# Splitting the second input chunk over both load queues, cutting the rope table in three, and reordering the last vector steps of a two-layer block

## The chip, the cores and the metric

The program runs on 8 NeuronCores of one Trainium2 chip. Every core runs the same instructions on its own data. The metric is device time in microseconds (us) of the slowest of the eight cores, so a core that comes out early does nothing for it.

## The reference

The input is x of 2 sequences, 1024 positions, 128 features. Two layers follow one another:

```
xn = layernorm(x)
s  = rope_attention(xn)                # softmax((rope(xn Wq) rope(xn Wk)^T) / sqrt(128)) (xn Wv) Wo
g  = silu(fp4_ffn(xn))                 # blockwise rounded x and weights; silu(gate) * up, down
x  = x + s * g
xn = layernorm(x)
s  = layernorm(xn + fast_weight_attention(xn)) * ln_g + ln_b     # 16 heads of 64, batch axis = sequences
g  = silu(moe_ffn(xn))                 # 4 experts, 2 of them used, gelu
out = x + s * g
```

Each core computes the output of one block of 128 positions of both sequences. The first attention's keys need all 1024 positions, so every core normalises and transposes the whole of x.

## The kernel before

The program is written engine by engine, with semaphores set and waited for by hand: the order of the source is the order of each engine's queue. The five streams are SyncE (SP), which only issues transfers, GpSimd (POOL), ScalarE (ACT), VectorE (DVE) and TensorE (PE).

**The loads.** Transfers are issued in two queues, SP's and ACT's, and a queue's transfers are taken up in the order in which they are issued. The input x comes in four chunks of 256 positions (256 KB each, 2 KB for each of 128 partitions). Chunk 0 is divided: its upper 64 partitions come in SP's queue, the others in ACT's. Chunks 1 and 3 are in SP's queue, chunk 2 in ACT's. Behind the chunks stand in SP's queue `WGU` (gate and up weights, 384 KB), the second half of the rope table, `WD`, and the weights of the second layer; in ACT's queue `WA` (384 KB, the six 128x128 matrices of the first attention) and the first half of the rope table (512 KB). DVE waits for the first half of the table before the rotated queries (L593) and the keys of chunks 0 and 1 (L610), and for the second half before the keys of chunks 2 and 3.

**The start.** For each chunk DVE takes the statistics of four tiles (L507, L516, L521), POOL the power -1/2 (L272), DVE the negated mean (`nmr`, L526). In DVE's order the statistics of chunk 1 come ahead of the normalising of chunk 0 (L549 to L551). ACT (L335) and for two tiles DVE (L529) normalise, PE transposes (L950), ACT copies the transposed chunk (L340), and PE makes the keys (L955). PE's order is: 36 products of the identity with itself (L937, their result is not used), transposes of chunk 0, 5 identity products, the product of two matrices of `WA` (L960), the queries (L963), 5 identity products, transposes of chunk 1, 5 identity products, transposes of chunk 2, keys of chunks 0 and 1 (L955), transposes of chunk 3. L960 waits for `WA`.

**The end.** PE's last products (L1152) give the second attention's output, sequence 0 and then sequence 1. DVE then adds the residual (`attended`, L880), takes statistics (`statistic2`, L883; `moments2`, L886; `variance2`, L889), POOL makes the power -1/2 (L314), DVE centres and scales (`centred`, L892) and writes the result (`result`, L896), after which SP issues the output of that sequence (L251). The products with the gate (`gscale`, L902; `gbias`, L905 and L909; both lie in the buffer QP) cover both sequences and stand between these steps.

Of the kernel before, what the change touches and what calls it, by code (L numbers as in the profile page):

```python
# [7 lines left out]
P = 128  # L8
SEQS, SEQ, D = 2, 1024, 128
BLOCKS = SEQ // P  # L10
HALF = SEQ // 2
# [18 lines left out]
def recurrent_d2_kernel(nc, x, w_attn0, w_gate_up, w_down, rope, w_qkvb, w_o, rows, w1, b1, w2, b2, out):  # L30
    fp32 = mybir.dt.float32
    ALU = mybir.AluOpType
# [9 lines left out]
    with ctx:  # L42
        def sb(name, shape, dt=fp32):
            return ctx.enter_context(nc.sbuf_tensor(name, shape, dt))
# [4 lines left out]
        def sem(name):  # L49
            return ctx.enter_context(nc.semaphore(name))  # L50
# [8 lines left out]
        ROPE = XN_ROPE[:, 2 * SEQ:4 * SEQ].rearrange("p (m s) -> p m s", m=2)  # L59
# [13 lines left out]
        ROWS = sb("ROWS", [P, 2 * D + EXPERTS])  # L73
# [74 lines left out]
        gm = sb("gm", [P, SEQS, D])  # L148
        gscale, gbias = QP[:, 1, 0, :, :], QP[:, 1, 1, :, :]
# [27 lines left out]

        x_in = [sem(f"x_in{n}") for n in range(CHUNKS)]
        wgu_in, wd_in, wa_in = sem("wgu_in"), sem("wd_in"), sem("wa_in")
        rope_in = [sem(f"rope_in{h}") for h in range(2)]  # L180
        wb_in, w1_in, b1_in, w2_in = sem("wb_in"), sem("w1_in"), sem("b1_in"), sem("w2_in")
        wo_in, b2_in, rows_in = sem("wo_in"), sem("b2_in"), sem("rows_in")
        ident_zeroed, const_ready = sem("ident_zeroed"), sem("const_ready")
# [40 lines left out]
        def by_seq(ap):  # L224
            return ap.rearrange("p (t k) -> p t k", t=SEQS)
# [5 lines left out]
        def load_x(queue, n, rows):  # L231
            queue.dma_start(X[rows, 2 * n:2 * n + 2, :, :], x[rows, 2 * n:2 * n + 2, :, :]).then_inc(x_in[n], 16)

        @block.sync
        def _(sp):
            load_x(sp, 0, slice(0, P // 2))
            load_x(sp, 1, slice(0, P))
            load_x(sp, 3, slice(0, P))
            sp.dma_start(WGU_ALL[:, :].rearrange("p (n c k) -> p n c k", n=2, c=3), w_gate_up).then_inc(wgu_in, 16)
            sp.dma_start(ROPE[:, :, HALF:SEQ], rope[:, :, HALF:SEQ]).then_inc(rope_in[1], 16)  # L240
            sp.dma_start(WD[:, :], w_down).then_inc(wd_in, 16)
            sp.dma_start(WB[:, :], w_qkvb).then_inc(wb_in, 16)
            sp.dma_start(W1[:, :].rearrange("p (e f) -> p e f", e=EXPERTS), w1.rearrange("e d f -> d e f")).then_inc(w1_in, 16)
            sp.dma_start(ROWS[:, :], rows).then_inc(rows_in, 16)
            sp.dma_start(B1[:, :], b1).then_inc(b1_in, 16)
            sp.dma_start(B2[:, :], b2).then_inc(b2_in, 16)
            sp.dma_start(W2[:, :, :], w2.rearrange("e (c p) d -> p (e c) d", p=P)).then_inc(w2_in, 16)
            sp.dma_start(WO[:, :, :], w_o).then_inc(wo_in, 16)
            for t in range(SEQS):
                sp.wait_ge(out_ready, t + 1)  # L250
                sp.dma_start(out[:, t, :], OUT[:, t, :]).then_inc(out_sent, 16)  # L251
            sp.wait_ge(out_sent, 16 * SEQS)
# [69 lines left out]
        def _(act):  # L322
            sc = nc.scalar
            load_x(act, 0, slice(P // 2, P))
            load_x(act, 2, slice(0, P))
            act.dma_start(WA[:, :, :], w_attn0).then_inc(wa_in, 16)
            act.dma_start(ROPE[:, :, 0:HALF], rope[:, :, 0:HALF]).then_inc(rope_in[0], 16)
            act.wait_ge(const_ready, 1)
            sc.activation(table[:, :], minus_half[:, 0:1], ACT.Exp)

# [157 lines left out]
        def _(dve):  # L488
            v = nc.vector
            steps = [0]  # L490

            def mark(ins):
                steps[0] += 1
                ins.then_inc(dve_step, 1)
                return steps[0]

            def need(step):
                dve.wait_ge(dve_step, step)
# [7 lines left out]
            def one_statistic(col):  # L506
                return v.bn_stats(st[:, col, :], X[:, col // 2, col % 2, :])  # L507

            def statistics(n):
                dve.wait_ge(x_in[n], (32, 16, 16, 16)[n])  # L510
                return [mark(one_statistic(col)) for col in range(4 * n, 4 * n + 4)]

            def moments(n, steps):
# [32 lines left out]
            def rounded(q, a, e):  # L546
                return v.scalar_tensor_tensor(a, q[4][:, e], 1.5 * STEP, a, ALU.max, ALU.subtract)

            spread(0, moments(0, statistics(0)))  # L549
            k = moments(1, statistics(1))  # L550
            normalise(0)  # L551
            spread(1, k)
# [21 lines left out]
            dve.wait_ge(x_sized, 1)  # L574
            k = mark(rounded(q_x, a, e))
            s3 = moments(3, statistics(3))
            normalise(2)
            spread(3, s3)
# [25 lines left out]
            def chunk(n):  # L604
                return slice(2 * n * P, 2 * n * P + 2 * P)

            def roped(n, table, dst):
                dve.wait_ge(k_done, n + 1)
                dve.wait_ge(rope_in[n // 2], 16)
                return v.tensor_tensor(dst[:, :, chunk(n)], by_seq(K_SLOTS[n]),  # L610
                                       ROPE[:, table, chunk(n)].unsqueeze(1).broadcast_to([P, SEQS, 2 * P]), ALU.mult)

            def cosine(n):
                roped(n, 0, KC).then_inc(kc_ready, 1)

            def sine(n):
                roped(n, 1, KS).then_inc(ks_ready, 1)
# [172 lines left out]
            kb = mark(v.tensor_scalar(sig[:, :, :], tb[:, :, :], 0.5, 0.5, ALU.mult, ALU.add))  # L790
# [64 lines left out]
            for half in range(2):  # L855
                cols = slice(half * 512, half * 512 + 512)
# [21 lines left out]
            def attended(t):  # L878
                dve.wait_ge(wo_done, t + 1)
                return mark(v.tensor_tensor(y1[:, t, :], WO_SLOTS[t], x1n[:, t, :], ALU.add))  # L880

            def statistic2(t):
                return mark(v.bn_stats(st2[:, t, :], y1[:, t, :]))  # L883

            def moments2(t):
                return mark(v.bn_aggr(mv2[:, t, :], st2[:, t, :]))  # L886

            def variance2(t):
                v.tensor_scalar(ve2[:, t:t + 1], mv2[:, t, 1:2], EPS, None, ALU.add).then_inc(var2_ready, 1)  # L889

            def centred(t):
                return mark(v.scalar_tensor_tensor(yn[:, t, :], y1[:, t, :], mv2[:, t, 0:1], gscale[:, t, :], ALU.subtract, ALU.mult))  # L892

            def result(t):
                dve.wait_ge(rstd2_ready, t + 1)
                v.scalar_tensor_tensor(OUT[:, t, :], yn[:, t, :], rstd2[:, t:t + 1], gbias[:, t, :], ALU.mult, ALU.add).then_inc(out_ready, 1)  # L896

            dve.wait_ge(moe_tanh, 1)
            kg = mark(v.scalar_tensor_tensor(gm[:, :, :], tm[:, :, :], 1.0, mo[:, 1, :, :], ALU.add, ALU.mult))
            ky = attended(0)  # L900
            need(kg)
            kg = mark(v.tensor_tensor(gscale[:, :, :], gm[:, :, :], ROWS[:, 0:D].unsqueeze(1).broadcast_to([P, SEQS, D]), ALU.mult))  # L902
            need(ky)
            ky = statistic2(0)
            kb = mark(v.tensor_tensor(gbias[:, :, :], gm[:, :, :], ROWS[:, D:2 * D].unsqueeze(1).broadcast_to([P, SEQS, D]), ALU.mult))  # L905
            need(ky)
            ky = moments2(0)
            need(kb)
            kb = mark(v.tensor_tensor(gbias[:, :, :], gbias[:, :, :], x1[:, :, :], ALU.add))  # L909
            need(ky)  # L910
            variance2(0)
            need(kg)
            kc = centred(0)
            ky = attended(1)
            need(ky)
            ky = statistic2(1)
            need(kc)
            need(kb)
            result(0)
            need(ky)  # L920
            need(moments2(1))
            variance2(1)
            need(centred(1))
            result(1)


# [304 lines left out]
```

## Time and profile before

| what | value |
|---|---|
| median of 3 runs | 80.29 us (80.24 to 80.77) |
| the profiled execution | 80.27 us |
| its span on the slowest core (core 5) | 78.5 us |
| spans of the eight cores | 75.6 to 78.5 us |
| busy on core 5: PE, DVE, ACT, POOL | 67.6, 60.7, 42.1, 23.4 us |
| bytes moved on a core | 7.62 MB |

The span runs from the first to the last instruction of a core; 1.8 us of the time lie around it. All times of the trace are counted from the start of the core's span. "Landing" is the moment at which a transfer's semaphore is full, counted from the start of its issue.

### The profile page before, as it was taken

How to read it: one execution, taken by the hardware profiler on the slowest of the kernel's cores; microseconds unless marked ns; L12 is line 12 of the kernel's file. 1: busy time of each engine (PE TensorE's matmuls, PEld its weight loads, DVE VectorE, ACT ScalarE, POOL GpSimd, SP SyncE). 2: the span in 40 equal slices, each digit the busy share in tenths (PEclk: the TensorE clock that was granted, in tenths of full speed). 3: DMA queues.
4: the chain of work that ended last, by engine and by line, in shares of the span. 5: the costliest groups of instructions: out<-in, count | busy, mean ns of one | idle time of the engine just before them, and what ended most of it. 6: DMA issues, size and time to landing. Idle time of an engine off the chain costs nothing.

```text
span 78.5 us, 1128 instructions; the slowest of 8 cores (75.6 to 78.5 us)
## 1 busy us (share of the span) xinstructions
PE 67.6 (86%) x366; PEld 50.5 (64%) x366; DVE 60.7 (77%) x185; ACT 42.1 (54%) x91; POOL 23.4 (30%) x30
## 2 busy tenths in 40 slices
PE   2997039999999999989998999999999999999500
PEld 2996029884543555788974444555799999999400
DVE  0024199999799999998946166989999999987960
ACT  0340048899700646998250899899755453537000
POOL 4005013799208221000022000917998000000230
PEclk9999995599999999999999999999999999999995
DMA  0888899999899991000000000000000000000011
GB/s 0 132 64 70 306 374 298 333 359 252 240 304 359 316 315 71 4 0 0 0 0 0 0 0 0 0 0 0 8 0 0 0 0 0 0 8 4 0 33 33
DMA packets 3502, 7.62 MB, mean 97 GB/s; under 512 B 420, under 2 KB 936, under 8 KB 3368
## 3 DMA queue, kind: packets, MB, share of 16 engines
q1 hardware_dynamic: 2856, 6.23, 29.0%
q10 hardware_dynamic: 640, 1.31, 5.6%
q8 instruction: 3, 0.05, 0.3%
q14 instruction: 3, 0.02, 0.1%
HBM read 7.41 MB, written 0.13 MB: 96 GB/s over the span
## 4 chain that ended last, share of the span: by engine, by line
DVE 44%; PE 25%; DMA 10%; ACT 9%; issue 5%; POOLq 1%; SPq 1%; POOL 1%; DVEq 0%
DMA X<-in_x 10%; PE R L1070 7%; DVE dots L766 5%; DVE fs L762 4%; DVE KCS L610 3%; DVE smax L640 3%; DVE WB L769 3%; PE HH L937 3%; PE R L950 3%; DVE mo L861 2%; PE HH L1032 2%; PE HH L1070 2%; PE HH L963 2%; ACT XN_ROPE L335 2%; DVE KCS L758 2%
## 5 line engine op out<-in xcount | busy, mean ns | idle before, releaser
L305 POOL TENSOR_TENSOR PRT<-KCS 128x1024 f32<-128x1024 f32 x4 | 9.4, 2361 | 7.9 <-DVE KCS L758 7.9
L937 PE MATMUL HH<-ident 128*128 128x128 f32 x51 | 8.7, 339 | 1.5 <-POOL ident L262 1.5
L507 DVE BATCH_NORM_STATS2 st<-X 128x6 f32<-128x128 f32 x16 | 3.7, 279 | 8.2 <-DMA X<-in_x 8.2
L1131 PEld LDWEIGHTS R<-W,hT 128*128 128x128 f32 x64 | 8.9, 191 | 0.9 <-ACT hT L474 0.4
L1131 PE MATMUL R<-W,hT 128*128 128x128 f32 x64 | 9.3, 276 | 0.0
L335 ACT ACTIVATE XN_ROPE<-X,nmr,rstd 128x128 f32<-128x128 f32 x14 | 5.9, 483 | 6.3 <-DVE nmr L526 6.3
L937 PEld LDWEIGHTS HH<-ident 128*128 128x128 f32 x51 | 8.0, 181 | 1.8 <-POOL ident L262 1.5
L474 ACT ACTIVATE hT<-HH,B 128x256 f32<-128x256 f32 x14 | 6.4, 474 | 4.2 <-PE HH L1121 4.2
L1121 PE MATMUL HH<-x1T,W 128*128 128x256 f32 x28 | 8.1, 384 | 0.0
L1070 PE MATMUL R<-WB,x1T 128*128 128x512 f32 x16 | 7.5, 597 | 0.5 <-ACT x1T L416 0.5
L272 POOL TENSOR_TENSOR rstd<-ve,minus_half 128x4 f32<-128x4 f32 x4 | 4.3, 1067 | 10.5 <-DVE ve L521 10.5
L950 PE MATMUL R<-ident,XN_ROPE 128*128 128x128 f32 x16 | 3.1, 290 | 3.7 <-DVE XN_ROPE L529 3.6
L758 DVE SCALAR_TENSOR_TENSOR KCS<-R,XN_ROPE 128x1024 f32<-128x1024 f32 x3 | 3.7, 1225 | 3.0 <-ACT XN_ROPE L448 3.0
L314 POOL TENSOR_TENSOR rstd<-ve,minus_half 128x1 f32<-128x1 f32 x2 | 1.2, 588 | 14.4 <-DVE ve L889 14.4
L1070 PEld LDWEIGHTS R<-WB,x1T 128*128 128x128 f32 x16 | 2.9, 190 | 3.8 <-issue 3.8
L950 PEld LDWEIGHTS R<-ident,XN_ROPE 128*128 128x128 f32 x16 | 2.0, 140 | 5.1 <-DVE XN_ROPE L529 3.9
L1121 PEld LDWEIGHTS HH<-x1T,W 128*128 128x128 f32 x28 | 4.4, 191 | 0.9 <-issue 0.5
L300 POOL TENSOR_TENSOR rstd<-ve,minus_half 128x1 f32<-128x1 f32 x2 | 1.1, 561 | 12.4 <-DVE ve L734 12.4
L762 DVE TENSOR_REDUCE fs<-KCS 128x16 f32<-128x1024 f32 x4 | 4.8, 1213 | 0.0
L766 DVE TENSOR_REDUCE dots<-PRT 128x16 f32<-128x1024 f32 x4 | 4.7, 1200 | 0.0
L448 ACT ACTIVATE XN_ROPE<-XN_ROPE 128x1024 f32<-128x1024 f32 x4 | 4.2, 1055 | 0.1
L444 ACT ACTIVATE XN_ROPE<-R 128x1024 f32<-128x1024 f32 x3 | 3.1, 1020 | 2.1 <-PE R L1070 2.1
(225 smaller groups left out, 156.5 us busy)
## 6 DMA issues: line engine op xcount, KB each, us to landing
WB<-in_w_qkvb SPq DMA_DIRECT2D x1, 1546.0 KB, 16.7
W<-in_w SPq DMA_DIRECT2D x1, 1024.0 KB, 19.4
X<-in_x SPq DMA_DIRECT2D x2, 256.0 KB, 8.5
XN_ROPE<-in_rope ACTq DMA_DIRECT2D x1, 512.0 KB, 13.5
XN_ROPE<-in_rope SPq DMA_DIRECT2D x1, 512.0 KB, 13.8
WO<-in_w_o SPq DMA_DIRECT2D x1, 512.0 KB, 17.8
WA<-in_w_attn ACTq DMA_DIRECT2D x1, 384.0 KB, 9.7
WGU<-in_w_gate_up SPq DMA_DIRECT2D x1, 384.0 KB, 11.5
```

Source lines behind the costliest of these rows:

```text
L272: gp.tensor_tensor(rstd[:, cols], ve[:, cols], minus_half[:, :], ALU.pow).then_inc(rstd_ready, 1)
L305: gp.tensor_tensor(PD[:, n, :], F[:, f0, :], F[:, f1, :], ALU.mult).then_inc(prod_ready, 1)
L335: sc.activation(XN[:, i, t, :], X[:, i, t, :], ACT.Identity, bias=nmr[:, col:col + 1], scale=rstd[:, col:col + 1]).then_inc(xn_act, 1)
L474: sc.activation(hT[:, f, :], H[f], ACT.Gelu, bias=B1[:, f:f + 1]).then_inc(hT_ready, 1)
L758: v.scalar_tensor_tensor(F[:, n, :], QK_SLOTS[n][:, :], 0.0, EX[:, n, :], ALU.max, ALU.add).then_inc(feat_ready, 1)
L762: return mark(v.tensor_reduce(fs[:, n, :], by_head(F[:, n, :]), axis=X_AX, op=ALU.add))
L766: return mark(v.tensor_reduce(dots[:, n, :], by_head(PD[:, n, :]), axis=X_AX, op=ALU.add))
L937: tr(HH[:, 512:512 + P], ident[:, :], ident[:, :])
L950: last = tr(XT_SLOTS[n][:, (2 * t + i) * P:(2 * t + i + 1) * P], XN[:, 2 * n + i, t, :], ident[:, :])
L1070: return mm(R[:, m * 512:m * 512 + 512], x1T[:, t, :], WB[:, col + m * 512:col + m * 512 + 512], start=True, stop=True)
L1121: mm(H[f], W1[:, f * P:(f + 1) * P], x1T[:, :, :].rearrange("p t k -> p (t k)"), start=True, stop=True).then_inc(mlp1_done, 1)
L1131: last = mm(y, hT[:, f, t * P:(t + 1) * P], W2[:, f, :], start=f == ex * FT, stop=f == (ex + 1) * FT - 1)
```

## The change

Three things change. The second chunk of x (chunk 1) is divided over both queues, as chunk 0 was: 64 partitions in SP's queue, 64 in ACT's, each the second transfer of its queue. The rope table comes in three pieces: columns 0 to 255 in SP's queue ahead of `WGU`, columns 256 to 511 in ACT's queue behind `WA`, columns 512 to 1023 in SP's queue behind `WGU`; a row of a piece is 1 KB for the first two and 2 KB for the third. At the end, DVE's statistics and variance of sequence 1 and the centring of both sequences come ahead of sequence 0's result, and the product for `gscale` moves behind both steps of `gbias`.

```diff
         @block.sync
         def _(sp):
             load_x(sp, 0, slice(0, P // 2))
-            load_x(sp, 1, slice(0, P))
+            load_x(sp, 1, slice(0, P // 2))
             load_x(sp, 3, slice(0, P))
+            load_rope(sp, 0)
             sp.dma_start(WGU_ALL[:, :].rearrange("p (n c k) -> p n c k", n=2, c=3), w_gate_up).then_inc(wgu_in, 16)
-            sp.dma_start(ROPE[:, :, HALF:SEQ], rope[:, :, HALF:SEQ]).then_inc(rope_in[1], 16)
+            load_rope(sp, 2)
...
             load_x(act, 0, slice(P // 2, P))
+            load_x(act, 1, slice(P // 2, P))
             load_x(act, 2, slice(0, P))
             act.dma_start(WA[:, :, :], w_attn0).then_inc(wa_in, 16)
-            act.dma_start(ROPE[:, :, 0:HALF], rope[:, :, 0:HALF]).then_inc(rope_in[0], 16)
+            load_rope(act, 1)
...
             def statistics(n):
-                dve.wait_ge(x_in[n], (32, 16, 16, 16)[n])
+                dve.wait_ge(x_in[n], (32, 32, 16, 16)[n])
...
             def roped(n, table, dst):
                 dve.wait_ge(k_done, n + 1)
-                dve.wait_ge(rope_in[n // 2], 16)
+                dve.wait_ge(rope_in[min(n, 2)], 16)
```

The new helper that issues a piece of the table:

```
def load_rope(queue, n):
    cols = slice((0, 256, 512)[n], (256, 512, SEQ)[n])
    queue.dma_start(ROPE[:, :, cols], rope[:, :, cols]).then_inc(rope_in[n], 16)
```

SP's queue from its start, before (64x512 is half a chunk of x, 128x512 a whole one):

```order
L232 DMA X<-in_x 64x512
L232 DMA X<-in_x 128x512 x2
L239 DMA WGU<-in_w_gate_up 128x768
L240 DMA XN_ROPE<-in_rope 128x2x512
L241 DMA WD<-in_w_down 128x352
```

and of the changed kernel:

```order
L232 DMA X<-in_x 64x512 x2
L232 DMA X<-in_x 128x512
L236 DMA XN_ROPE<-in_rope 128x2x256
L244 DMA WGU<-in_w_gate_up 128x768
L236 DMA XN_ROPE<-in_rope 128x2x512
L246 DMA WD<-in_w_down 128x352
```

Ahead of `WGU` there stood 640 KB in this queue, and now stand 768 KB. ACT's queue from its start, before:

```order
L232 DMA X<-in_x 64x512
L232 DMA X<-in_x 128x512
L326 DMA WA<-in_w_attn 128x768
L327 DMA XN_ROPE<-in_rope 128x2x512
L329 ACT_TABLE_LOAD
```

and of the changed kernel:

```order
L232 DMA X<-in_x 64x512 x2
L232 DMA X<-in_x 128x512
L332 DMA WA<-in_w_attn 128x768
L236 DMA XN_ROPE<-in_rope 128x2x256
L335 ACT_TABLE_LOAD
```

Ahead of `WA` there stood 384 KB in this queue, and now stand 512 KB. DVE's last steps before, from the first `variance2` on (y is `attended`, ve `variance2`, mv `moments2`; QP<-y,mv,QP is `centred`, QP<-QP,rstd `result`):

```order
L889 TENSOR_SCALAR ve<-mv 128x1
L892 SCALAR_TENSOR_TENSOR QP<-y,mv,QP 128x128
L880 TENSOR_TENSOR y<-R,x1n 128x128
L883 BN_STATS st<-y 128x6
L896 SCALAR_TENSOR_TENSOR QP<-QP,rstd 128x128
L886 BN_AGGR mv<-st 128x2
L889 TENSOR_SCALAR ve<-mv 128x1
L892 SCALAR_TENSOR_TENSOR QP<-y,mv,QP 128x128
L896 SCALAR_TENSOR_TENSOR QP<-QP,rstd 128x128
```

and of the changed kernel (here with the buffers' numbers, y1 for y and so on):

```order
L895 TENSOR_SCALAR ve2<-mv2 128x1
L886 TENSOR_TENSOR y1<-R0,x1n 128x128
L889 BN_STATS st2<-y1 128x6
L898 SCALAR_TENSOR_TENSOR QP<-y1,mv2,QP 128x128
L892 BN_AGGR mv2<-st2 128x2
L895 TENSOR_SCALAR ve2<-mv2 128x1
L898 SCALAR_TENSOR_TENSOR QP<-y1,mv2,QP 128x128
L902 SCALAR_TENSOR_TENSOR QP<-QP,rstd2 128x128 x2
```

Sequence 0's centring now follows sequence 1's `attended` and `statistic2`, and sequence 0's result has moved from ahead of the second `moments2` to behind the second `centred`.

## Rows read from the trace of the kernel before

**Rows 1.** Spans and granted TensorE clock, four of the eight cores.

```profile
core 2: 78.1 us, clock 0.969
...
core 5: 78.5 us, clock 0.968
core 6: 77.8 us, clock 0.971
core 7: 75.8 us, clock 0.995
```

**Rows 2.** Chain that ended last, core 5: start us, us, what.

```profile
1.39 8.11 DMA X<-in_x
```

**Rows 3.** PE in order of time, cores 5, 5, 5, 2, 6, 6, 7; brackets: idle before.

```profile
11.04 0.98 PE L950 MATMUL R<-ident,XN_ROPE 128*128 128x128 f32 x4 [3.61 <-DVE XN_ROPE L529]
...
12.79 0.64 PE L960 MATMUL YY<-WA 128*128 128x128 f32 x2
...
17.12 1.02 PE L955 MATMUL HH<-XNT,WA 128*128 128x512 f32 x2
...
16.73 1.02 PE L955 MATMUL HH<-XNT,WA 128*128 128x512 f32 x2
...
11.63 0.57 PE L960 MATMUL YY<-WA 128*128 128x128 f32 x2 [2.49 <-DMA WA<-in_w_attn]
...
16.46 1.02 PE L955 MATMUL HH<-XNT,WA 128*128 128x512 f32 x2
...
14.41 1.02 PE L955 MATMUL HH<-XNT,WA 128*128 128x512 f32 x2
```

**Rows 4.** DVE in order of time on cores 5, 5, 6, 7.

```profile
9.53 0.88 DVE L507 BATCH_NORM_STATS2 st<-X 128x6 f32<-128x128 f32 x4 [2.79 <-DMA X<-in_x]
...
14.94 0.13 DVE L526 SCALAR_TENSOR_TENSOR nmr<-mv,rstd 128x4 f32<-128x4 f32 x1
...
5.89 0.86 DVE L507 BATCH_NORM_STATS2 st<-X 128x6 f32<-128x128 f32 x4
...
12.38 0.13 DVE L526 SCALAR_TENSOR_TENSOR nmr<-mv,rstd 128x4 f32<-128x4 f32 x1
```

**Rows 5.** One window of core 5: busy of each engine, then PEclk, DMA share, GB/s.

```profile
12.00:13.00 1.00, 1.00 (x7) 1.00 (x5) 1.00 (x6) 0.95 (x2) 0.41 (x1) 0.50 1.06 317
```

**Rows 6.** Core 5: two issues; GB/s in 40 slices of 1.96 us; issue to landing.

```profile
0.74 1.36 ACTq L232 DMA_DIRECT2D X<-in_x  x2
...
2.13 0.45 ACTq L326 DMA_DIRECT2D WA<-in_w_attn  x1
...
GB/s 0 132 64 70 306 374 298 333 359 252 240 304 359 316 315 71 4 0 0 0 0 0 0 0 0 0 0 0 8 0 0 0 0 0 0 8 4 0 33 33
...
WA<-in_w_attn ACTq DMA_DIRECT2D x1, 384.0 KB, 9.7
...
X<-in_x ACTq DMA_DIRECT2D x1, 256.0 KB, 8.9
...
X<-in_x ACTq DMA_DIRECT2D x1, 128.0 KB, 4.6
```

**Rows 7.** The last steps on core 5, all engines in order of time.

```profile
71.64 2.01 PE L1152 MATMUL R<-WO,XNT 128*128 128x128 f32 x16
...
73.84 0.34 DVE L892 SCALAR_TENSOR_TENSOR QP<-y,mv,QP 128x128 f32<-128x128 f32 x1
...
74.10 0.28 DVE L880 TENSOR_TENSOR y<-R,x1n 128x128 f32<-128x128 f32 x1
74.42 0.29 DVE L883 BATCH_NORM_STATS2 st<-y 128x6 f32<-128x128 f32 x1
...
74.99 0.17 DVE L886 BATCH_NORM_AGGREGATE mv<-st 128x2 f32<-128x6 f32 x1
...
75.20 0.15 DVE L889 TENSOR_SCALAR ve<-mv 128x1 f32<-128x1 f32 x1
...
76.12 0.35 DVE L896 SCALAR_TENSOR_TENSOR QP<-QP,rstd 128x128 f32<-128x128 f32 x1 [0.51 <-POOL rstd L314]
```

More of the change, by code:

```diff
@@ L179, in recurrent_d2_kernel @@
         wgu_in, wd_in, wa_in = sem("wgu_in"), sem("wd_in"), sem("wa_in")
-        rope_in = [sem(f"rope_in{h}") for h in range(2)]
+        rope_in = [sem(f"rope_in{n}") for n in range(3)]
         wb_in, w1_in, b1_in, w2_in = sem("wb_in"), sem("w1_in"), sem("b1_in"), sem("w2_in")
@@ L901, in _ @@
             need(kg)
-            kg = mark(v.tensor_tensor(gscale[:, :, :], gm[:, :, :], ROWS[:, 0:D].unsqueeze(1).broadcast_to([P, SEQS, D]), ALU.mult))
+            kb = mark(v.tensor_tensor(gbias[:, :, :], gm[:, :, :], ROWS[:, D:2 * D].unsqueeze(1).broadcast_to([P, SEQS, D]), ALU.mult))
             need(ky)
             ky = statistic2(0)
-            kb = mark(v.tensor_tensor(gbias[:, :, :], gm[:, :, :], ROWS[:, D:2 * D].unsqueeze(1).broadcast_to([P, SEQS, D]), ALU.mult))
-            need(ky)
-            ky = moments2(0)
             need(kb)
@@ L910, in _ @@
             need(ky)
+            ky = moments2(0)
+            kg = mark(v.tensor_tensor(gscale[:, :, :], gm[:, :, :], ROWS[:, 0:D].unsqueeze(1).broadcast_to([P, SEQS, D]), ALU.mult))
+            need(ky)
             variance2(0)
+            need(attended(1))
+            ky = statistic2(1)
             need(kg)
             kc = centred(0)
-            ky = attended(1)
             need(ky)
-            ky = statistic2(1)
+            need(moments2(1))
+            variance2(1)
+            kc1 = centred(1)
             need(kc)
@@ L919, in _ @@
             result(0)
[L920 to L923, printed above, removed]
+            need(kc1)
             result(1)
```

## Prediction

> **What bounds the kernel now.** I read the spans of the cores first. They differ by almost 3 us, and the three longest (5, 2, 6) are the three with the lowest mean clock [rows 1]. The metric is the slowest core, so the question is what cores 5, 2 and 6 have in common. The chain of waits on core 5 answers in part: it opens with 8.11 us of waiting for a transfer of x [rows 2]. In DVE's order of time that is chunk 1, whose statistics start at 9.53 after 2.79 us of idling [rows 4].
>
> Next I looked for the last point at which the cores differ. It is PE's first key product (L955): it starts at 17.12, 16.73, 16.46 and 14.41 us on cores 5, 2, 6 and 7 [rows 3]; taken from the spans of 78.5, 78.1, 77.8 and 75.8 us [rows 1] this leaves 61.4, 61.4, 61.3 and 61.4 us. Everything behind L955 therefore takes the same time on every core. The differences arise before L955, and a load that is needed behind it and lands in time is worth nothing. The reader is to see two legs that end at L955.
>
> DVE's leg: from chunk 1's statistics to the negated mean of chunk 2 is 14.94 - 9.53 = 5.41 us on core 5; from that mean to L955 is 14.41 - 12.38 = 2.03 us on core 7, where the normalising and its transposes end it [rows 3, 4]. So this leg reaches L955 7.44 us after chunk 1's statistics begin. On core 5 that is 16.97.
>
> PE's leg: from L960, which needs `WA`, to L955 is 4.33 us on core 5 and 4.83 on core 6 [rows 3]. PE runs there at 0.50 of its clock (the lower level, 1.2 GHz) [rows 5]; before that it had been idle for 3.61 us on core 5, and for 2.49 us on core 6 [rows 3]. Core 5 idled since chunk 1 was late: the normalising of chunk 0 stands behind chunk 1's statistics. Core 6 had its chunk 1 by 5.89 without a wait [rows 4] and idled for `WA`. On core 5 the legs end 0.15 us apart (16.97 and 17.12), on core 6 PE's leg alone decides.
>
> **The change, part by part.** *Chunk 1 over both queues.* It lands when the later half has landed. On core 5 chunk 0's ACT half lands at 0.74 + 4.6 = 5.3 and chunk 2, the next in that queue, at 1.4 + 8.9 = 10.3 (the two issues start at 0.74 and half of 1.36 later) [rows 6]. The new half-chunk of ACT's queue ends where the first half of that chunk 2 ended. Adding up the slices, the core's total is 259 + 126 + 137 = 522 KB at 7.85 us, 0.35 MB at 5.3 and 1.31 MB at 10.3 [rows 6]; half way in bytes, at 0.83 MB, is 8.9 us. The early end of the bounds: chunk 1 is complete when 512 KB and the lag of today's chunk 1 (it landed at 9.5, at a total of 1.03 MB where 768 KB were due, so 0.26 MB) have moved, 0.77 MB, or 8.7 us. The late end: ACT's queue is the slower one and nothing is gained. I take 8.9, since the rows of the same queue are nearest: 0.6 us earlier. DVE's leg then ends at 8.9 + 7.44 = 16.35. That both bounds lie so near to today's 9.5 is the slow stretch at the start, 64 to 70 GB/s between 4 and 7.85 us [rows 6]: it has to be over before anything lands.
>
> *WA behind 128 KB more.* Where the queues share evenly, 128 KB more in this one means 256 KB more in all; at the 330 to 374 GB/s of the fast slices [rows 6] that is 0.75 us. The low end is 0, if the queues share by rows: `WA` has rows of 3 KB, and its neighbour in SP's queue changes from chunk 3 (2 KB rows) and `WGU` (3 KB rows) to a rope piece with rows of 1 KB, so `WA` would gain in bytes what it lost in place. The high end goes by the pace of ACT's queue between chunk 2 (10.3) and `WA` (2.13 + 9.7 = 11.8): 384 KB in 1.5 us, which gives 0.5 us, and by that of its half-chunk to chunk 2, 256 KB in 5 us, which gives 2.5 us; the second is the slow stretch at the start and `WA` is not in it, so it is a bound only. I take 0.35, between the two rules of sharing.
>
> What this does to PE's leg. Core 6: L960 moves from 11.63 to 12.0, L955 from 16.46 to 16.8; a little less, as the low clock ends on its own, say 16.7. Core 5: the idle before chunk 0's transposes shrinks from 3.61 to 3.0 us; on core 6 the clock fell behind 2.49 us, so I leave it at the lower level here; L960 comes at 12.3 instead of 12.79, as `WA` at 11.8 + 0.35 allows, and L955 by core 5's own 4.33 at 16.65, by core 6's 4.83 at 17.1; I take 16.9. Core 2 lies between the two. The latest of the cores is then 16.9 instead of 17.12: **-0.2 us**. Only a core whose legs both move gains, and each late core has one leg that hardly does.
>
> *The rope pieces.* They are waited for at L593 and L610 on DVE. Since all cores need 61.4 us from L955 on, also those where DVE waited for the table, this wait lies beside other work: 0. The first piece moves from behind 768 KB of its queue to behind 512 KB, so it is no later either. `WGU` has 128 KB more ahead of it (0 to 0.75 us, as for `WA`); its first use on DVE comes behind both legs' last DVE step, and a later L593 is what core 6 has today, with the same 61.3 us behind L955. 512 transfers' rows of 1 KB in place of 256 of 2 KB move the same bytes. One more issue on SP (some 0.6 us) delays the issues behind it, whose data waits in the queue anyway.
>
> *The last steps.* After `variance2` of sequence 0, `centred` stood at 73.84 and `attended` of sequence 1 at 74.10 [rows 7]. Now `attended` takes the slot at 73.84; PE's last product ended at 71.64 + 2.01 = 73.65 [rows 7], so it need not wait, or hardly. `statistic2` follows 0.32 later (74.42 - 74.10) at 74.16. Then `centred` of sequence 0 in place of `result`: `moments2` came 0.57 after `statistic2` with that result between them. Now between 0.46 (a slot for the statistic and the 0.26 of a `centred`) and 0.57, so at 74.62 to 74.73 instead of 74.99. From there `variance2`, POOL and the last `result` keep their distance (75.20 to 76.12) [rows 7], and sequence 0's result fits beside POOL's work, where DVE idles today. That is 0.26 to 0.37 us earlier: **-0.3 us**, on every core. Sequence 0's output leaves some 0.4 us later, and the two outputs are then 0.6 us apart; an issue on SP takes 0.35 us, so the first does not hold up the second.
>
> Sum: 80.27 - 0.2 - 0.3 = 79.8 us for the profiled execution, which lies 0.02 us under the median of the runs; I forecast **79.8**.
>
> **The rivals.** (a) *The clock stays up.* If both halves of chunk 1 land early (8.7 us or before on core 5) and `WA` is not much later, PE idles less in one piece and the lower clock may not come. Then DVE's leg alone counts: 8.7 + 7.44 = 16.1 on core 5, and core 6, without its 4.83, lands near it or before. Start -1.0, end -0.3: 79.0. For it: core 7, whose loads are early, keeps 0.995 [rows 1]. Against it: core 6's idling is for `WA`, and the change puts more ahead of `WA`, not less.
>
> (b) *WA comes much later, and the kernel is slower.* On core 6 the leg is L960 + 4.83. It overtakes core 5's 17.12 from a delay of 0.66 us on, and uses up the gain of the end too from 0.96 us on. At 1.3 us (`WA` held up by more than the even share, between 0.75 and the 2.5 above) it gives 17.76, +0.64 - 0.3: 80.6. For it: `WA` is the thing core 6 waits for, on ACT's queue, which is the later of the two for chunk 0 as well. Against it: 384 KB of `WA` passed in 1.5 us on core 5.
>
> (c) *The queues share by rows.* Then `WA` keeps its time. Core 6 stays at 16.46, core 5 and 2 come to 16.7: start -0.4, with the end 79.6. The Trainium skill's page DMA: Bandwidth & Descriptors, section Queues, rings and completion order, states that each DMA engine takes turns between the queues packet by packet, a packet being a group of descriptors, and not byte by byte. The rows of this trace do not tell the two apart: the landings of both queues keep step where the rows of both are 2 to 3 KB.
>
> (d) *The end gains nothing*, since sequence 1's `attended` waits for PE after all: 80.1. PE's end of 73.65 is a modelled one and 0.2 us from the slot.
>
> **How the numbers follow.** A measurement of this kernel can tell about 1% (0.8 us) from no change. Forecast (79.5 to 80.1) 0.43; (a) 0.22, 78.7 to 79.4; (b) 0.18, 80.2 to 81.3; (c) 0.12, 79.4 to 79.7; (d) 0.05. Faster by over 1% means under 79.49: all of (a), half of (c) and a little of the forecast, 0.32. Slower by over 1% means over 81.09, the far part of (b): 0.06. Within 1%: 0.62. The range for 8 in 10 leaves out the lower part of (a) and the upper of (b): 78.9 to 80.6.
>
> **What would show it.** The changed profile should have: chunk 1's statistics on the slowest core near 8.9, neither under 8.6 nor over 9.3; L960 held up by `WA` on one or two cores, with the lower clock still granted around 12 to 15 us there; L955 on the slowest core at 16.9 and 61.1 us from it to the end (61.4 less the 0.3); no wait for the rope table at L593 on any core; DVE's last `variance2` 0.3 us nearer to PE's last product. It is wrong if the slowest core shows the full clock throughout (a), if its L955 comes behind 17.2 with `WA` as the releaser (b), or if the stretch behind L955 changes by more than the end's reordering.

## The result and the profile after

The changed kernel takes 81.6 us (median of 10 runs, 81.04 to 81.94), the kernel before beside it 80.38 us (10 runs, 80.05 to 80.94). The ratio is 1.0155 [1.0113, 1.0198]: it is slower, where I had forecast 79.8 us, and the time lies outside the range of 78.9 to 80.6. Two further executions on record took 80.35 and 81.48 us. In the experiments below a median is over all executions, while a ratio counts only those in which neither half of the chip ran slow and which lie within 1.5% of the kernel's fastest. The profiled execution took 81.04 us, 0.77 more than the 80.27 of before.

The spans come first again, as in [rows 1].

```profile
core 2: 78.2 us, clock 0.978
...
core 5: 79.3 us, clock 0.957
core 6: 76.0 us, clock 0.989
core 7: 77.5 us, clock 1.000
```

Core 6 has gained 1.8 us, cores 7 and 5 have lost 1.7 and 0.8. Core 5 is the longest and has the lowest clock. Its chain of waits (start us, us, what) opened with x in [rows 2]; now it opens with `WA`:

```profile
2.77 9.54 DMA WA<-in_w_attn
12.31 0.04 issue
12.35 0.80 PE YY L966 x2
13.14 1.71 PE HH L969 x4
14.85 1.07 PE HH L943 x5
...
17.84 0.69 PE R L956 x4
```

From the landing on there is only PE, one product after another, up to the first key product. The lines have moved: L956 are the transposes (L950 before), L966 the product of `WA` (L960), L961 the first key product (L955). PE in order of time on cores 5, 2, 6 and 7, to set against [rows 3]:

```profile
7.96 0.98 PE L956 MATMUL R<-ident,XN_ROPE 128*128 128x128 f32 x4 [0.84 <-DVE XN_ROPE L535]
...
12.35 0.80 PE L966 MATMUL YY<-WA 128*128 128x128 f32 x2 [2.86 <-DMA WA<-in_w_attn]
...
18.35 1.02 PE L961 MATMUL HH<-XNT,WA 128*128 128x512 f32 x2
...
12.48 0.49 PE L966 MATMUL YY<-WA 128*128 128x128 f32 x2 [2.80 <-DMA WA<-in_w_attn]
...
17.31 1.02 PE L961 MATMUL HH<-XNT,WA 128*128 128x512 f32 x2
...
11.84 0.49 PE L966 MATMUL YY<-WA 128*128 128x128 f32 x2 [1.16 <-DMA WA<-in_w_attn]
...
15.09 1.02 PE L961 MATMUL HH<-XNT,WA 128*128 128x512 f32 x2
...
16.62 1.02 PE L961 MATMUL HH<-XNT,WA 128*128 128x512 f32 x2
```

Core 5 used to idle for 3.61 us ahead of chunk 0's transposes; this has shrunk to 0.84, and 2.86 us of idling stand behind them instead, for `WA`. From the product of `WA` to the keys it takes 6.00 us on core 5, 4.83 on core 2 and 3.25 on core 6. The windows of core 5 (columns as in [rows 5]; the granted clock is the third from the end) say why:

```profile
11.00:12.00 1.00, 0.00 (x0) 0.00 (x0) 1.00 (x10) 0.52 (x2) 0.74 (x1) 0.69 0.98 283
12.00:13.00 1.00, 0.65 (x3) 0.65 (x4) 0.47 (x2) 0.00 (x0) 0.78 (x1) 0.50 1.09 331
...
17.00:18.00 1.00, 1.00 (x6) 1.00 (x6) 0.00 (x0) 0.41 (x1) 1.00 (x2) 0.50 1.01 334
18.00:19.00 1.00, 1.00 (x6) 0.73 (x5) 0.00 (x0) 0.45 (x1) 0.70 (x2) 0.90 0.92 280
```

The clock had fallen while PE idled, before `WA` was there, and it was at 0.50 (1.2 GHz) in every window from 12 to 18 us, so for all but the last 0.2 us of the leg. On core 2 the clock fell only at 13 to 14 us and was back at 16 to 17:

```profile
13.00:14.00 1.00, 1.00 (x4) 0.71 (x4) 0.51 (x1) 0.99 (x4) 1.00 (x2) 0.64 1.11 275
...
16.00:17.00 1.00, 1.00 (x8) 1.00 (x7) 0.18 (x1) 0.60 (x1) 1.00 (x1) 0.65 0.98 293
```

DVE was not what PE waited for on core 5. Here it is in order of time on cores 5, 5 and 7, against [rows 4] (L513 was L507, L532 was L526):

```profile
6.25 0.87 DVE L513 BATCH_NORM_STATS2 st<-X 128x6 f32<-128x128 f32 x4
...
11.86 0.13 DVE L532 SCALAR_TENSOR_TENSOR nmr<-mv,rstd 128x4 f32<-128x4 f32 x1
...
9.18 0.87 DVE L513 BATCH_NORM_STATS2 st<-X 128x6 f32<-128x128 f32 x4 [3.24 <-DMA X<-in_x]
```

Core 5's chunk 1 is taken up 3.3 us earlier than in [rows 4], and its DVE leg would reach the keys at 11.86 + 2.03 = 13.9. Core 7 has its chunk 1 at 9.18, and 9.18 + 7.44 = 16.62 is just where its keys start. Core 5's transfers (as in [rows 6]; the first row is GB/s in 40 slices of 1.98 us) show an early stretch at 169 to 264 GB/s in place of 64 to 132, and `WA` issued 0.64 us later, at 2.77:

```profile
GB/s 0 198 169 237 264 265 297 355 337 281 296 345 307 311 92 0 0 4 0 0 0 0 0 0 0 0 0 0 8 0 0 0 0 0 0 8 4 0 0 66
...
WA<-in_w_attn ACTq DMA_DIRECT2D x1, 384.0 KB, 9.5
```

Set against each other over the eight cores of this kernel, the one before and two more (one profile of each; e1 and e2 come from one chip):

| kernel | chunk 1's statistics, mean (latest) | `WA` landed, mean | cores idling over 1.8 us for `WA` | latest key product |
|---|---|---|---|---|
| before | 7.55 (9.53) | 10.7 | 1 | 17.12 |
| after | 7.44 (9.18) | 11.8 | 3 | 18.35 |
| old loads, new last steps (e1) | 7.77 (9.03) | 10.8 | 0 | 16.47 |
| new loads, old last steps (e2) | 6.75 (8.38) | 11.8 | 6 | 18.65 |

`WA` landed is the start of its issue (2.13 or 2.77 us, as on core 5) plus the time to its landing.

The end, core 5 again, against [rows 7]:

```profile
72.87 2.01 PE L1158 MATMUL R<-WO,XNT 128*128 128x128 f32 x16
...
74.93 0.14 DVE L895 TENSOR_SCALAR ve<-mv 128x1 f32<-128x1 f32 x1
75.00 0.28 DVE L886 TENSOR_TENSOR y<-R,x1n 128x128 f32<-128x128 f32 x1
...
75.31 0.29 DVE L889 BATCH_NORM_STATS2 st<-y 128x6 f32<-128x128 f32 x1
75.52 0.34 DVE L898 SCALAR_TENSOR_TENSOR QP<-y,mv,QP 128x128 f32<-128x128 f32 x1
75.77 0.18 DVE L892 BATCH_NORM_AGGREGATE mv<-st 128x2 f32<-128x6 f32 x1
75.98 0.15 DVE L895 TENSOR_SCALAR ve<-mv 128x1 f32<-128x1 f32 x1
...
76.91 0.35 DVE L902 SCALAR_TENSOR_TENSOR QP<-QP,rstd 128x128 f32<-128x128 f32 x1 [0.25 <-POOL rstd L319]
```

From PE's last product to the last result it is 76.91 - 72.87 = 4.04 us, before 76.12 - 71.64 = 4.48: 0.44 gained. From the first key product to the end of the span it is 60.9 to 61.0 us on seven cores, before 61.4. So the account of this execution closes: keys 18.35 - 17.12 = +1.23, end -0.44, together +0.79 for a measured +0.77.

### The profile page after: what moved, and what is told of

It is laid out like the page before. It is cut to its first block, busy times and chain, and to the rows that moved or that the text cites. A ratio compares the mean times of both kernels' runs of the same rounds, so it can differ in the third digit from the quotient of the medians.

```text
span 79.3 us, 1130 instructions; the slowest of 8 cores (75.9 to 79.3 us)
## 1 busy us (share of the span) xinstructions
PE 68.7 (87%) x366; PEld 51.5 (65%) x366; DVE 60.7 (77%) x185; ACT 42.3 (53%) x91; POOL 23.3 (29%) x30
## 4 chain that ended last, share of the span: by engine, by line
DVE 42%; PE 25%; DMA 12%; ACT 9%; issue 5%; ACTq 2%; POOLq 1%; POOL 1%; DVEq 0%
DMA WA<-in_w_attn 12%; PE R L1076 7%; DVE dots L772 5%; DVE fs L768 4%; DVE KCS L616 3%; DVE smax L646 3%; DVE WB L775 3%; PE HH L943 3%; DVE mo L867 2%; ACTq L232 2%; PE R L956 2%; PE HH L1038 2%; PE HH L1076 2%; PE HH L969 2%; ACT XN_ROPE L341 2%
## 5 line engine op out<-in xcount | busy, mean ns | idle before, releaser
L513 DVE BATCH_NORM_STATS2 st<-X 128x6 f32<-128x128 f32 x16 | 3.7, 278 | 5.0 <-DMA X<-in_x 5.0
L956 PE MATMUL R<-ident,XN_ROPE 128*128 128x128 f32 x16 | 3.9, 350 | 0.9 <-DVE XN_ROPE L535 0.8
L956 PEld LDWEIGHTS R<-ident,XN_ROPE 128*128 128x128 f32 x16 | 2.8, 184 | 2.3 <-DVE XN_ROPE L535 1.1
## 6 DMA issues: line engine op xcount, KB each, us to landing
XN_ROPE<-in_rope SPq DMA_DIRECT2D x1, 512.0 KB, 11.4
```

Source lines behind the costliest of these rows:

```text
L956: last = tr(XT_SLOTS[n][:, (2 * t + i) * P:(2 * t + i + 1) * P], XN[:, 2 * n + i, t, :], ident[:, :])
```

## The experiments

**The change in two halves.** e1 takes the new last steps alone, e2 the new loads alone.

```diff
 # e1_tail, against before: the order of the changed kernel, nothing else
             variance2(0)
+            need(attended(1))
+            ky = statistic2(1)
...
-            ky = attended(1)
...
+            need(moments2(1))
+            variance2(1)
+            kc1 = centred(1)
...
```

> Only the last vector steps are reordered, the loads are those of the kernel before. If the reordering is worth the 0.4 us that the changed kernel shows behind its first key product (61.4 us before, 60.9 to 61.0 after), this is about 0.4 us faster than the kernel before, ratio 0.995, and the first key product stays where it was. If that 0.4 us came from the loads (a later start that overlaps something behind it), it is 1.00.

Measured: 79.28 us (79.15 to 79.7) beside 79.9, ratio 0.9925 [0.9899, 0.9951]. It is the fastest kernel of this study, and faster than both. Core 2, one of its latest:

```profile
11.91 0.41 PE L960 MATMUL YY<-WA 128*128 128x128 f32 x2
...
16.47 1.02 PE L955 MATMUL HH<-XNT,WA 128*128 128x512 f32 x2
```

No wait for `WA`, and the keys 7.44 us behind its chunk 1 (9.03). Behind the keys it takes 60.9 us on this core.

```diff
 # e2_loads, against before: the load part of the diff above, nothing else
-            load_x(sp, 1, slice(0, P))
+            load_x(sp, 1, slice(0, P // 2))
...
+            load_rope(sp, 0)
...
+            load_x(act, 1, slice(P // 2, P))
...
```

> Only the loads are changed, the last steps are those of the kernel before. If the loss is the loads' alone and the end gains 0.4 us, this is the slowest of all: about 1.6 us over the kernel before, ratio 1.02, with 61.4 us behind the first key product. If the end's reordering is part of the loss, it is faster than the changed kernel.

Measured: 81.76 us (6 runs, 80.55 to 82.38) beside 79.9, ratio 1.0135 [1.0055, 1.0216] from three of them. By the medians the loads cost 1.9 us, more than the changed kernel lost; the ratio alone would not show the "more". 61.3 to 61.4 us lie behind the keys on seven cores. Cores 2 and 7:

```profile
12.58 0.79 PE L966 MATMUL YY<-WA 128*128 128x128 f32 x2 [2.78 <-DMA WA<-in_w_attn]
...
18.65 1.02 PE L961 MATMUL HH<-XNT,WA 128*128 128x512 f32 x2
...
12.30 0.79 PE L966 MATMUL YY<-WA 128*128 128x128 f32 x2 [2.63 <-DMA WA<-in_w_attn]
...
18.24 1.02 PE L961 MATMUL HH<-XNT,WA 128*128 128x512 f32 x2
```

These are the legs of 6 us again. So the end is a gain and the loads are the loss: the two medians over that of before, 0.992 and 1.023, multiply to 1.015, what the whole change cost.

**The loads in two halves.** e3 divides chunk 1 and leaves the rope table in its two pieces, e4 the reverse.

```diff
 # e3_split, against before
-            load_x(sp, 1, slice(0, P))
+            load_x(sp, 1, slice(0, P // 2))
...
+            load_x(act, 1, slice(P // 2, P))
...
```

> Only chunk 1 of x is divided over both queues; the rope table stays in two halves behind WGU and WA. Theory W: what costs is that the first attention's weights stand behind 128 KB more in ACT's queue, PE idles for them and the clock falls; then this alone loses most of the 1.6 us (1 us or more, ratio 1.013 to 1.02) and the wait for the weights shows on two or three cores. Theory R: what costs is the rope piece with its 1 KB rows between the x chunks and WGU, which takes the DMA engines' time from the weights; then this loses little or gains (ratio 0.995 to 1.005).

Measured: 83.06 us (6 runs, 82.52 to 83.4 and one of 91.33), ratio 1.0374 [1.0309, 1.0439]. Every core waits for `WA`, for 1.33 to 4.87 us. Core 3, PE:

```profile
14.48 0.80 PE L961 MATMUL YY<-WA 128*128 128x128 f32 x2 [4.87 <-DMA WA<-in_w_attn]
...
19.29 1.02 PE L956 MATMUL HH<-XNT,WA 128*128 128x512 f32 x2
```

The expectation had the direction and not the size. On this core the leg from the product of `WA` is 4.81 us, no longer than core 6's before; the late landing itself, at 14.5, is what moves the keys to 19.29.

```diff
 # e4_rope, against before
+            load_rope(sp, 0)
...
-            sp.dma_start(ROPE[:, :, HALF:SEQ], rope[:, :, HALF:SEQ]).then_inc(rope_in[1], 16)
+            load_rope(sp, 2)
...
-            act.dma_start(ROPE[:, :, 0:HALF], rope[:, :, 0:HALF]).then_inc(rope_in[0], 16)
+            load_rope(act, 1)
...
```

> Only the rope table is cut in three and its first piece moved ahead of WGU; chunk 1 stays whole in SP's queue. Theory W: nothing is added ahead of the first attention's weights in their own queue, so the time stays within 0.4 us of the kernel before (ratio 0.997 to 1.005). Theory R: 1 us or more is lost here, ratio over 1.012.

Measured: 79.84 us, ratio 0.9991 [0.9953, 1.0029]: no difference that can be told. The mean landing of `WA` over the cores, from its issue, orders the four kinds of loads: chunk 1 whole 8.6 us (before) and 8.7 (e1), with the rope pieces as well 8.1 (e4); chunk 1 divided 9.0 (e2), without the rope pieces 10.2 (e3). Dividing puts 0.64 us on the issue on top. So `WA` lands 0.5 to 1.2 us earlier where a rope piece with rows of 1 KB stands ahead of `WGU` in SP's queue than where `WGU` with rows of 3 KB follows the chunks. These are means of single profiles, and the pieces differ in size (256 and 384 KB) as well as in their rows; no run separates the two. The 1.3 us between e3 and e2 (83.06 and 81.76) go with that.

**Is it the idling, by way of the clock?** Here the loads stay as in the changed kernel, and twelve more products with the identity (the chain above has 1.07 us for five at the lower clock, so 2.6 us for twelve there, and half of that at the full one) fill PE's idle time before `WA`.

```diff
 # g5_busy (also e5_busy and f5_busy), against the changed kernel
             transpose_xn(0)
-            identities(5)
+            identities(17)
             pe.wait_ge(wa_in, 16)
```

> The changed kernel with 17 identity products instead of 5 behind chunk 0's transposes, so that TensorE works where it idled for the first attention's weights. It adds 12 x 0.11 = 1.3 us of work ahead of their product. Theory C (half of the loss is the clock that falls behind the idling): the lower clock disappears from most cores that wait for the weights, the slowest core's first key product comes near 16.5 to 17 instead of 18.35, and the kernel is 1 us or more faster than the changed one, 80.6 or less. Theory D (the weights' landing alone decides): no gain, or up to 1.3 us of loss where the weights were in time, 81.6 to 82.5.

> The same kernel as e5_busy, whose runs fell on a chip that granted about 0.86 of the clock from 22 us on, also to the kernel before (86.8 us), so that its time says nothing; its first 20 us ran at full clock and showed no lower clock behind the weights' wait, with the first key product at 14.9 to 16.9. Theory C expects 80.6 or less, about the time of the kernel before; theory D 81.6 to 82.5.

> The changed kernel with 17 identity products instead of 5 behind chunk 0's transposes. Two chips that held the clock down from 22 to 24 us on showed its first 20 us without a lower clock and its first key product at 16.9 and 15.8 on the latest core, against 18.35 in the changed kernel. If the clock is what turned a late landing into the loss (theory C), this takes 1.2 us or more off the changed kernel, to the kernel before or under it, ratio 0.985 to 1.0. Theory D (the late landing alone) expects the changed kernel's 1.0155 or more.

The first two ran on chips that granted most cores, with the kernel before too, a lower clock from some point between 22 and 27 us on (core 0 of e5: 0.84 from 24 to 26 us and 0.81 behind it). The times there, 87.07 and 83.35 us beside 86.8 and 83.03 for the kernel before, decide little, as the changed kernel itself was not run on these chips; the first 20 us come ahead of that and can be read. Core 0 of f5:

```profile
12.34 0.49 PE L966 MATMUL YY<-WA 128*128 128x128 f32 x2 [1.50 <-DMA WA<-in_w_attn]
...
15.50 1.02 PE L961 MATMUL HH<-XNT,WA 128*128 128x512 f32 x2
```

`WA` came at the same time as on core 5 of the changed kernel (12.34 and 12.35), and the keys started at 15.50 instead of 18.35. The clock was at 1.00 in every window up to there. That is 2.85 us between two cores whose `WA` came at the same time, one with the longer filler and one without. Neither e5 nor f5 had a lower clock on any core between 9 and 19 us, and their latest key products were at 16.87 and 15.79. Over all profiles: with 17 identities (e5, f5, g5; 24 cores) no leg was over 3.52 us; with 5 (after, e2, g0) twelve cores waited over 1.8 us for `WA`, and eleven of them had legs of 4.58 to 6.07 us, the twelfth 3.15. So the lower clock lengthens the leg, and work ahead of the wait keeps the leg short; a wait alone does not always bring the lower clock.

On the last chip g5 took 80.63 us (6 runs, 78.86 to 83.82) where the changed kernel, run again as g0, took 81.82 (12 runs, 80.15 to 83.28) and the one before 80.11. The spread is wider than the 1.2 us between the medians, so the times do not show that the filler is a gain.

> The changed kernel itself, so that the three versions that follow are compared with it on one chip: 1.0155 times the kernel before, as measured.

The ratio of g0 to before is 1.0066 [1.0016, 1.0116], from 4 of its 12 executions; its median over all of them is 1.7 us above that of before. Its profile (83.28 us, the longest of the twelve) shows a second way to be late. Core 4:

```profile
14.78 0.79 PE L966 MATMUL YY<-WA 128*128 128x128 f32 x2 [2.74 <-DMA WA<-in_w_attn]
...
20.49 1.02 PE L961 MATMUL HH<-XNT,WA 128*128 128x512 f32 x2
```

`WA` landed 11.8 us behind its issue there, 2.4 us later than on core 5 of the first profile, and the leg of 5.71 us at the lower clock came on top. With the shortest leg of any profile, 3.05 us, the keys would still have started at 17.8.

The trace of g5 shows where the filler fails: on cores that waited for chunk 1, the clock falls before the filler or in it (0.50 from 11 to 13 us on cores 1 and 3, from 13 to 15 on core 4), and the longer filler can then take its time from the path. Cores 1, 1, 4 and 4:

```profile
14.21 0.39 PE L966 MATMUL YY<-WA 128*128 128x128 f32 x2
...
17.26 1.02 PE L961 MATMUL HH<-XNT,WA 128*128 128x512 f32 x2
...
14.74 0.64 PE L966 MATMUL YY<-WA 128*128 128x128 f32 x2
...
18.26 1.02 PE L961 MATMUL HH<-XNT,WA 128*128 128x512 f32 x2
```

On core 1 `WA` had landed at 11.5 (2.77 + 8.7), and its product waited behind the filler until 14.21; DVE's leg would have ended at 8.62 + 7.44 = 16.06, 1.2 us ahead of the keys; how much of that is the filler's and how much the lower clock's is not measured. On core 4, the slowest, it was not the filler: `WA` landed only at 14.4 (2.90 + 11.5), and the filler held its product up by 0.3 us.

**Is it the place of `WA`?** Two ways to bring it forward. The first sends the two matrices of L966 as a transfer of their own (128 KB), and the three that the queries and keys need as a second one (192 KB, the unused slot 3 left out).

```diff
 # e6_wa_parts (f6 the same; e7: the same against e1), against the changed kernel
-            act.dma_start(WA[:, :, :], w_attn0).then_inc(wa_in, 16)
+            act.dma_start(WA[:, 4:6, :], w_attn0[:, 4:6, :]).then_inc(wvo_in, 16)
+            act.dma_start(WA[:, 0:3, :], w_attn0[:, 0:3, :]).then_inc(wa_in, 16)
...
-            pe.wait_ge(wa_in, 16)
+            pe.wait_ge(wvo_in, 16)
...
+            pe.wait_ge(wa_in, 16)
```

PE now waits for the first part ahead of L966 and for the second ahead of the queries.

> The changed kernel with the weights of the first attention in two transfers, first the two matrices of the first product (128 KB), then the three of queries and keys (192 KB); the one matrix that no product reads is left out (64 KB). If the place of the weights in ACT's queue is what costs, their first product starts 1 us earlier and the kernel gains 0.8 to 1.5 us over the changed one (80.1 to 80.8). If the idling before x is what lowers the clock, it gains under 0.3 us.

> The kernel before with the new last steps and with the weights in the same two transfers; chunk 1 stays whole. Before, only one of the three late cores waited for the weights and two for chunk 1; so I expect little over the last steps alone: ratio 0.985 to 0.993 to the kernel before, the last steps alone gave 0.9925.

> The same kernel as e6_wa_parts, run again for the same reason. If the place of the weights in ACT's queue is what costs, 80.1 to 80.8; if not, within 0.3 us of the changed kernel's 81.6.

Measured, against the kernel before on the same chips, which held the clock down: e6 1.0187 [1.0144, 1.0231], from two executions; e7 1.0006 [0.9970, 1.0043], from three, where the last steps alone had 0.9925 on another chip; f6 85.89 us beside 83.03. None of them is a gain. For e6 the changed kernel's 1.0155 lies within the interval, so that it is worse than that is not shown by its time. Core 2 of f6:

```profile
12.17 0.57 PE L967 MATMUL YY<-WA 128*128 128x128 f32 x2 [3.21 <-DMA WA<-in_w_attn]
13.57 2.05 PE L971 MATMUL HH<-XNT,WA 128*128 128x256 f32 x4 [0.84 <-DMA WA<-in_w_attn]
...
19.25 1.04 PE L962 MATMUL HH<-XNT,WA 128*128 128x512 f32 x2
```

The wait is there twice. Over the eight cores the first part landed at 10.1 us in e6 and 10.8 in f6, earlier than the whole in the changed kernel (11.8), but the second at 12.2 and 12.7, later, though only 320 KB are sent in place of 384. PE waited for the second part on seven cores of e6 (0.28 to 1.88 us) and on all of f6 (0.84 to 1.95). The first product gained and the keys did not.

The second way puts `WA` ahead of the last chunk of its queue.

```diff
 # g8_wa_first (also e8 and f8), against the changed kernel
-            load_x(sp, 3, slice(0, P))
+            load_x(sp, 2, slice(0, P))
...
-            load_x(act, 2, slice(0, P))
             act.dma_start(WA[:, :, :], w_attn0).then_inc(wa_in, 16)
+            load_x(act, 3, slice(0, P))
```

> The changed kernel with chunk 2 in SP's queue and chunk 3 in ACT's, behind the weights, which so have 256 KB ahead of them in their queue instead of 512 KB. Chunk 1 stays divided. If the weights behind the divided chunk are the whole cause, no core waits for them longer than 1 us, the first key product comes at 15.5 to 16.5 on the slowest core and the kernel takes 78.0 to 79.3 (ratio 0.975 to 0.99). If dividing chunk 1 costs by itself (both queues have to be served before it counts), it stays over 80.3.

> The same kernel as e8_wa_first, run again for the same reason; its first 20 us showed the weights' product at 9.4 to 11.3 and the first key product at 15.0 to 15.9. If the weights behind the divided chunk are the whole cause, 78.0 to 79.3 us, ratio 0.975 to 0.99; if dividing chunk 1 costs by itself, over 80.3.

> The changed kernel with chunks 2 and 3 exchanged between the queues and the weights ahead of chunk 3. Its first 20 us on the same two chips had the first key product at 15.9 and 16.4 on the latest core. If the weights' place is the cause, ratio 0.975 to 0.99 to the kernel before; if dividing chunk 1 costs by itself, over 1.0.

Measured: g8 80.03 us (12 runs, 79.36 to 82.28 and one of 88.17), ratio to before 0.9974 [0.9939, 1.0009]; against g0 on that chip (80.15 to 83.28) 1.8 us less in the medians. `WA` lands 7.2 us behind its issue in the mean instead of 9.3, no core of this profile waits for it, and the latest key product is at 16.97. Core 7, where it stands:

```profile
9.33 0.87 DVE L513 BATCH_NORM_STATS2 st<-X 128x6 f32<-128x128 f32 x4 [2.74 <-DMA X<-in_x]
...
14.88 0.13 DVE L532 SCALAR_TENSOR_TENSOR nmr<-mv,rstd 128x4 f32<-128x4 f32 x1
```

That is DVE's leg to within 0.2 us (9.33 + 7.44 = 16.77), with chunk 1 at 9.33, hardly before the 9.53 of [rows 4]. So the order of the queue takes the loss away, but no gain of the divided chunk 1 is to be seen: the new last steps are in it, and they alone gave 0.9925 [0.9899, 0.9951]. The two intervals overlap a little and stem from two chips, so that g8 is behind e1 is likely and not shown. Behind the keys core 2 waited 0.98 us for `WGU` and 1.31 for `WD` and had 62.6 us to the end instead of 60.9; it was not the slowest. e8 (87.29 us beside 86.8) and f8 (83.08 beside 83.03), the same kernel on the chips that held the clock down, had their latest key product at 15.88 and 16.37. There three cores each still waited for `WA`, for 1.32 to 1.93 and 0.62 to 2.02 us.

**Both together.** g10 is g8 with eleven identities in place of five, f9 is f8 with `WA` in two transfers.

> The kernel of g8 with 11 identity products instead of 5 behind chunk 0's transposes, 0.65 us of work. Where the weights still came late in g8 it keeps TensorE at work. If both causes are right it is the fastest, 0.2 to 0.6 us under g8; if the weights are in time everywhere it is the same or 0.3 us slower.

> f8_wa_first with the weights in the two transfers of f6_wa_parts. If after f8's exchange the weights still decide on some cores, 0.3 to 0.6 us faster than f8; if DVE's leg from chunks 1 and 2 decides there, the same as f8 within 0.2 us.

g10: 80.44 us, ratio 1.0015 [0.9984, 1.0046], not better than g8; no core of g8's profile had idled for `WA` any more, so the filler had little to fill. f9: 84.71 us beside 83.03, against 83.08 for f8 on the same chip: the two transfers cost time here as well, though f9 spreads from 82.85 to 87.31 (and one execution of 174.92).

## Why the prediction was wrong

Step by step, as the prediction has them.

- *All cores need 61.4 us behind the first key product, and two legs end there.* Right, and what the rest of the study stood on: 60.9 to 61.0 on seven cores after, 61.3 to 61.4 on seven in e2. The exceptions are cores with early keys: core 3 after, with its keys at 14.13, had 61.8, as DVE waited 1.28 us for `WGU`; cores 4 and 5 waited 1.52 and 1.22 for it and lost nothing by it, as their keys came later. DVE's leg of 7.44 us gives 16.62 on core 7, as measured, and 16.47 on core 2 of e1.
- *Chunk 1 at 8.9 on the slowest core, 8.7 to 9.5.* Half right. The latest core had it at 9.18. On core 5 its statistics started at 6.25, far outside the bounds, because the slow stretch at the start was not there on that core. I had read this stretch as fixed. It was on cores 1 and 7 instead (33 and 46 GB/s in the third slice), the two with chunk 1 at 9.13 and 9.18. Over eight cores the mean is 7.44 instead of 7.55 here, and 6.75 and 6.63 (e2, e3) against 7.77 and 7.83 (e1, e4) on one chip, so the gain changes from profile to profile and is small at the latest core, which is the one that counts.
- *`WA` 0.35 us later, bounds 0 and 0.75, up to 2.5.* For the two cores that I had looked at it was 0.2 to 0.5 later (core 5: 11.8 to 12.3; core 6, whose product waits for it: 11.63 to 11.84). But the mean over the cores moved from 10.7 to 11.8, above the 0.75, since the cores that had `WA` early have it late now. I took the two worst cores of one execution as if late were a property of the core. In g0's profile, on another chip, the latest landing was at 14.7, 2.9 us behind the latest one of before (11.8): there this step too was mis-sized, beyond its outer bound.
- ***PE's leg from the product of `WA`, 4.33 to 4.83 us, carried over.* This is the step that failed.** On cores 2 and 4 it was 4.83 and 4.82; on core 5 it was 6.00. In the profile before, core 5's idle time lay ahead of chunk 0's transposes, and the low stretch was over at about 15.4, 1.7 us before its keys. With chunk 0 done early the idle time lies directly ahead of `WA`, and the leg ran at 0.50 nearly from end to end (until 18.2). Without this the slowest core would have been core 2 with 17.31, +0.2 us, and the kernel 80.0 by the same account. The other 1.04 us are the longer stretch on core 5. No leg in the profiles of the kernel before, e1 and e4 (24 cores) was over 4.91; in the changed loads (after and e2, 16 cores) three were at 5.9 to 6.1, and in g0 one of eight at 5.71.
- *The rope pieces cost nothing.* They cost nothing alone (e4), and with chunk 1 divided they win back about 1.3 us of the loss (e3 against e2). No core waited for the table at its first use in the changed kernel. In e3, with two pieces, all eight did, for 0.95 to 3.20 us, and seven of them still had 61.3 to 61.4 us behind the keys: as predicted, this wait lies beside other work.
- *The last steps, -0.3 (0.26 to 0.37).* Right in the mechanism, a little too small: 0.44 in the trace, 0.6 us in the ratio of e1. Between the two `variance2` 0.37 us went (1.42 to 1.05), the upper bound; 0.08 more went ahead of the first one (2.14 to 2.06 from PE's last product), which I had not counted.

Of the rivals it was (b): `WA` as the releaser and the keys behind 17.2, the mark that the prediction had set for being wrong. I had it at 0.18 with 80.6 us and at most 81.3. It speaks of a delay of 1.3 us at a leg of 4.83, and what came in the profiled execution was a smaller delay on the worst core and a longer leg. In g0's profile both came, a delay of about 3 us and a leg of 5.71, and in e3's the delay at a leg of 4.81. The argument against it (384 KB of `WA` passed in 1.5 us on core 5) was taken from one core and failed with them. (a), the clock stays up, happened on cores 0, 1, 3, 6 and 7 and is of no use as long as one core has it otherwise.

On (c): the Trainium skill, page DMA: Bandwidth & Descriptors, section Queues, rings and completion order, has the engines take turns between queues packet by packet. The traces agree as far as they go: `WA` lands 0.5 to 1.2 us sooner where its neighbour is the rope piece with rows of 1 KB (8.1 against 8.6 and 8.7; 9.0 against 10.2), but no run changed the rows alone. It only softens the 128 KB that stand ahead.

Open: why two cores with the same idle time ahead of `WA` (2.80 and 2.86 us) had legs of 4.83 and 6.00 us; why `WA` lands only at 14.4 to 14.7 us on the latest core of three profiles (e3, g0, g5), and by how much that decides other executions; why the early stretch moves at 169 to 264 GB/s on one core and 64 to 132 on the same core before, and why chunk 1 is late on two cores in most profiles. The size of the clock's share in the median is not settled either: the pair 18.35 and 15.50 shows 2.85 us on one core, and the timed comparison of g5 with g0 is 1.2 us within a wider spread. Moving `WA` forward (g8) removed the loss, but it moved chunks 2 and 3 as well.

## What to carry to other kernels

When one load is brought forward, write down what stands behind it in every queue it touches, and price that load's first user by what its engine does in the meantime: for TensorE a wait directly ahead of its critical products can cost twice, once as the wait and once as the lower clock behind it (here 2.86 us of idling and, against a core at the full clock, 2.85 us). Judge by the worst of all cores over several profiles, and do not carry a leg's duration over from a core that got to it in another way. An edit with a sure gain at the end should be tried apart from one with a doubtful gain at the start; here it was the only half worth keeping.

## What the runs showed of the hardware

- The low stretch of the granted clock comes in unlike lengths: in the changed kernel by the windows 3.4 us on core 2 (13.3 to 16.7) and 6.8 on core 5 (11.4 to 18.2), with idle times of 2.80 and 2.86 us ahead of `WA` on both. Idle times of 2.48 us (core 7, ahead of chunk 0's transposes) and 2.63 (core 1) left the clock at 1.00, where 2.49 us on core 6 before [rows 3] had a fall in it: 0.95 in the window from 11 to 12 us, 0.50 from 12 to 15.
- Two transfers of 128 and 192 KB in place of one of 384 KB: the first landed earlier in the mean of eight cores (10.1 and 10.8 us in e6 and f6, the whole at 11.8) and the second later (12.2 and 12.7). Where the two stood beside each other on one chip, the kernel with two was the slower by the median (f9 84.71, f8 83.08 us).
- Some chips hold the clock down: on two of the four of the experiments most cores were granted about 0.81 of it behind 26 us, for stretches or to the end, and the kernel before took 86.8 and 83.03 us there instead of 79.9 to 80.4. It can spare a die: cores 4 and 5 of e5 had 1.00 throughout.
